# The row factors of a graph attention kernel, broadcast from DRAM in two transfers of two heads

### What is the reference?

```python
h = (x @ W).reshape(Bs, Ns, HEADS, OUT_F)
s_src = jnp.einsum('bnhd,dh->bnh', h, a_src)
s_dst = jnp.einsum('bnhd,dh->bnh', h, a_dst)
e = jax.nn.leaky_relu(s_src[:, :, None, :] + s_dst[:, None, :, :], negative_slope=0.2)
att = jnp.where(adj[..., None] > 0, e, MASK_VAL)
att = jax.nn.softmax(att, axis=2)
h_prime = jnp.einsum('bijh,bjhd->bihd', att, h)
# layer 2: the same with its own W_proj, attn_src and attn_dst
```

### What was edited?

`tbc` takes the pair of heads as an argument and moves two heads of the four. It is called twice in a row, where it was called once. The landing semaphores of the broadcast are doubled, one set for each pair; `gw` waits for that of its own pair, and `trow` waits for both before it overwrites the DRAM row three graphs later.

```diff
--- before.py
+++ after.py
@@ -193,7 +193,7 @@
         self.la = Landing([sem("s_la")])
         self.lx = Landing([sem(f"s_lx{k}") for k in range(NX)])
         self.lw = Landing([sem(f"s_lw{k}") for k in range(NS)], 2)
-        self.lt = Landing([sem(f"s_lt{k}") for k in range(NS)], 2)
+        self.lt = [Landing([sem(f"s_lt{q}{k}") for k in range(NS)], 2) for q in range(2)]
         self.lw3 = Landing([sem(f"s_lw3{k}") for k in range(NS)])
         self.lt3 = Landing([sem(f"s_lt3{k}") for k in range(NS)], 2)
         self.so = Landing([sem(f"s_so{k}") for k in range(NX)])
@@ -316,7 +316,7 @@
     def gvals(self, b, L): pass
     def grow(self, b, L): pass
     def trow(self, b, L): pass
-    def tbc(self, b, L): pass
+    def tbc(self, b, L, pr): pass
     def gw(self, b, L, c, i): pass
     def gpv(self, b, L, c, i): pass
     def gden(self, b, L, c): pass
@@ -1055,7 +1055,7 @@
         self.take(f"PG{jp}{i}", k.gpv[L].at(b, 3 * c + 2))
         self.wait_ge(*k.gtc[L].at(b, 0))
         self.wait_ge(*k.lm[0].at(b))
-        self.wait_ge(*k.lt.nth(b, L - 1))
+        self.wait_ge(*k.lt[pr].nth(b, L - 1))
         for h in range(2):
             u, hh = 2 * i + h, 2 * pr + h
             e.scalar_tensor_tensor(out=p[:, u, :], in0=s.T[hh], scalar=s.tcg[:, 1, hh, jt:jt + 1], in1=s.mT[:, jt, :],
@@ -1234,16 +1234,17 @@
         e, k, s = self.e, self.k, self.k.of(b)
         self.wait_ge(*k.spc[L].at(b, 0))
         if b >= NS:
-            self.wait_ge(*k.lt.nth(b - NS, L - 1))
+            for q in range(2):
+                self.wait_ge(*k.lt[q].nth(b - NS, L - 1))
         e.dma_start(k.t_d[b % NS, L].rearrange("h (t i) -> (h t) i", t=NT), s.tr[:, :]).then_inc(k.lw.of(b), 16)
 
     @step
-    def tbc(self, b, L):
+    def tbc(self, b, L, pr):
         e, k, s = self.e, self.k, self.k.of(b)
         self.wait_ge(*k.lw.nth(b, L - 1))
-        row = k.t_d[b % NS, L].rearrange("h i -> (h i)")
-        e.dma_start(s.g[:, :, :].rearrange("p h i -> p (h i)"),
-                    row[None, :].to_broadcast([128, 4 * N])).then_inc(k.lt.of(b), 16)
+        row = k.t_d[b % NS, L, 2 * pr:2 * pr + 2].rearrange("h i -> (h i)")
+        e.dma_start(s.g[:, 2 * pr:2 * pr + 2, :].rearrange("p h i -> p (h i)"),
+                    row[None, :].to_broadcast([128, 2 * N])).then_inc(k.lt[pr].of(b), 16)
 
     @step
     def rrow(self, b):
@@ -1700,12 +1701,14 @@
         b0, b1, b3, b4, b5 = it, it - 1, it - 3, it - 4, it - 5
         do.rbc(b5)
         do.trow(b3, 1)
-        do.tbc(b3, 1)
+        do.tbc(b3, 1, 0)
+        do.tbc(b3, 1, 1)
         do.store(b5)
         do.load(b1)
         do.masks_t(b1, 0)
         do.trow(b3, 2)
-        do.tbc(b3, 2)
+        do.tbc(b3, 2, 0)
+        do.tbc(b3, 2, 1)
         do.masks_t(b1, 1)
         do.loada(b0)
         do.rrow(b4)
```

### What did one profiled run look like?

One profiled execution on the slowest core, in us unless ns is written; L12 is line 12 of the kernel. 1 busy time (PEld: TensorE's weight loads), 2 busy tenths in 40 slices (PEclk: granted clock), 3 DMA queues, 4 the chain that ended last, 5 costly groups with the idle time before them and its releaser, 6 DMA issues.

```text
span 4087.4 us, 80874 instructions
## 1 busy us (share of the span) xinstructions
PE 3930.4 (96%) x33830; PEld 2065.8 (51%) x33892; DVE 3201.5 (78%) x6281; ACT 2121.0 (52%) x3297; POOL 352.2 (9%) x465
## 2 busy tenths in 40 slices
PE   5799999999999999999999999999999999999996
PEld 2345555455555455555455555455555455555553
DVE  6587778887778887778887778887778877778854
ACT  3455555655555654555554455555455554555532
POOL 0001001001000001000101000001000000100000
PEclk9899999999999999999999999999999999999997
DMA  3011211111211111211112111112211111111000
GB/s 109 32 32 58 58 53 37 43 43 58 58 51 39 41 44 58 58 48 42 32 53 58 58 46 44 32 53 58 58 39 48 32 55 58 58 38 42 22 32 32
DMA packets 212395, 195.29 MB, mean 48 GB/s; under 512 B 144448, under 2 KB 179008, under 8 KB 203584
## 3 DMA queue, kind: packets, MB, share of 16 engines
q1 hardware_dynamic: 212032, 190.12, 15.9%
HBM read 138.95 MB, written 17.56 MB: 38 GB/s over the span
## 4 chain that ended last, share of the span: by engine, by line
PE 88%; DVE 4%; DMA 3%; ACT 2%; issue 1%; POOL 1%; SPq 0%; POOLq 0%; DVEq 0%; ACTq 0%
PE M L445 11%; PE M L458 11%; PE O L496 10%; PE S L379 7%; PE S L553 6%; PE O L392 6%; PE M L522 6%; PE O L569 6%; PE O L511 5%; PE M L469 4%; PE M L435 3%; PE M L420 3%; PE O L404 3%; PE M L533 3%; PE M L610 2%; PE O L581 1%
## 5 line engine op out<-in xcount | busy, mean ns | idle before, releaser
L1061 DVE SCALAR_TENSOR_TENSOR PG<-g,tcg,mT 128x512 f32<-128x512 f32 x1024 | 705.7, 738 | 269.8 <-DMA g<-t_rows 233.3
L652 ACT ACTIVATE PP<-S,reach 128x1024 f32<-128x1024 f32 x512 | 544.9, 1112 | 332.4 <-PE S L379 282.0
L940 DVE TENSOR_TENSOR PP<-PP,mT 128x1024 f32<-128x1024 f32 x512 | 603.1, 1213 | 13.6 <-ACT PP L652 12.8
L496 PE MATMUL O<-PG,V 128*32 128x512 f32 x4096 | 525.0, 604 | 21.4 <-DVE PG L1061 21.4
L682 ACT ACTIVATE z<-x,nb,rs 128x256 f32<-128x256 f32 x384 | 202.5, 591 | 585.5 <-DVE nb L931 585.5
L445 PE MATMUL M<-hT,W 128*128 128x512 f32 x1024 | 459.3, 602 | 2.3 <-ACT hT L692 2.0
L458 PE MATMUL M<-W,H 128*128 128x256 f32 x2048 | 459.7, 378 | 0.0
L458 PEld LDWEIGHTS M<-W,H 128*128 128x128 f32 x2048 | 377.3, 189 | 71.7 <-issue 10.6
L771 ACT ACTIVATE PP<-S,sh 128x1024 f32<-128x1024 f32 x256 | 277.1, 1113 | 180.2 <-PE O L569 86.8
L1172 POOL TENSOR_SCALAR ve<-mv 128x4 f32<-128x4 f32 x192 | 87.5, 455 | 3153.6 <-DVE mv L899 2938.2
L949 DVE TENSOR_TENSOR Q<-PP 128x1024 f32<-128x1024 f32 x256 | 301.4, 1218 | 25.0 <-PE O L404 25.0
(11 more groups left out here) (134 smaller groups left out, 5091.8 us busy)
## 6 DMA issues: line engine op xcount, KB each, us to landing
g<-t_rows SPq DMA_DIRECT2D x64, 1024.0 KB, 4.7
adj<-adj_in SPq DMA_DIRECT2D x32, 1024.0 KB, 5.6
x<-x_in SPq DMA_DIRECT2D x32, 512.0 KB, 3.8
z<-t_rows SPq DMA_DIRECT2D x64, 256.0 KB, 3.9
out<-x SPq DMA_DIRECT2D x32, 512.0 KB, 2.9
W<-w_in SPq DMA_DIRECT2D x1, 3072.0 KB, 12.8
mT<-z SPq DMA_TRANSPOSE x128, 2.5
m<-V SPq DMA_TRANSPOSE x128, 2.5
```

The costliest lines, as they stand in the source:

```text
L496: m = e.matmul(k.O[0][r:r + 32, :], s.V[:, jt, 64 * hh + 32 * v:64 * hh + 32 * v + 32], p[:, u, :], start=(jt == 0), stop=(jt == NT - 1))
L652: e.activation(p[:, 2 * pair:2 * pair + 2, :], k.S[:, 2 * pair:2 * pair + 2, :], ACT.Exp, bias=k.reach[:, 7:8], scale=SC0).then_inc(k.e0.s ...
L940: e.tensor_tensor(p[:, 2 * pair:2 * pair + 2, :], p[:, 2 * pair:2 * pair + 2, :], s.mT[:, jt:jt + 1, :].to_broadcast([128, 2, N]), ALU.mul ...
L1061: e.scalar_tensor_tensor(out=p[:, u, :], in0=s.T[hh], scalar=s.tcg[:, 1, hh, jt:jt + 1], in1=s.mT[:, jt, :], op0=ALU.max, op1=ALU.mult).th ...
```

### How fast was the old version?

| | |
|---|---|
| median of three runs | 4099.08 us (4099.06 to 4100.69) |
| profiled execution | 4089.18 us, span 4087.4 us |
| TensorE matmuls (PE) busy | 3930.4 us, 96% |
| VectorE (DVE) busy | 3201.5 us, 78% |
| ScalarE (ACT) busy | 2121.0 us, 52% |
| GpSimd (POOL) busy | 352.2 us, 9% |
| DMA, mean over 16 engines | q1 15.9% of the span |
| chain that ended last | PE 88%, DVE 4%, DMA 3%, ACT 2%, issue 1%, POOL 1% |

### What did the forecast say?

The prediction took TensorE to bound the kernel: 3.6 us off at the ends and perhaps 1 in the middle, against 0.5 for issues, made about 4 us less (0.1%), so 4095 us, range 4087 to 4101.

### What happened to the run time?

New time over old: 0.9962, so close to no change.

The kernel with the change takes 4083.18 us (median of 5 runs, 4080.79 to 4092.60), against 4099.08 us (4091.86 to 4100.81) before on the same chip: a ratio of 0.9962, 95% interval 0.9951 to 0.9973. By the ratio that is 15.6 us, 0.38% (11.1 to 20.1 us by the interval). The profiled execution took 4080.79 us, its span is 4079.0 us.

What follows compares the result with a forecast made beforehand.

Steps and rivals of the forecast that it cites:

- That TensorE bounds the kernel, and that VectorE's wait for the broadcast is mostly harmless: Between 490 and 3700 us TensorE is busy 3174 of 3210 us; of VectorE's 233.3 us of waiting it saw 21.4.
- That the first two heads' half lands about 0.9 us sooner than the whole: Weight-row broadcast: 512 KB landed in 3.8 us, 1024 KB in 4.7, so the first half should come about 0.9 us sooner.
- That nobody waits for the second half: The second half lands one issue (0.35 us) later, but VectorE asks for it over 5.4 us of work after the first.
- That TensorE really waits for the broadcast only while the pipeline fills and drains, with 1 us for the iterations of the middle: Four broadcasts on the chain while filling and draining are what TensorE really waits for; the middle gives perhaps 1 us more.
- That the ends give 3.6 us: Filling and draining pipeline: four broadcasts on the chain, each 0.9 us shorter, take 3.6 us off.
- The 0.5 us against the change: On SyncE, mostly idle, 64 more issues and waits cost an estimated 0.5 us.
- The rival: Steady part: an exposed wait of 0.3 us in each of 32 iterations adds 10 us, to 4109; slower by over 0.2%: 0.05.

### Why was the prediction wrong?

The main cause of the 15.6 us is that in the steady part TensorE does wait for the row factors of layer 1, in those iterations in which they land late, and the first half lands 0.7 us sooner. Cutting layer 1's broadcast alone gave 11.0 us, layer 2's alone 4.5; cutting both but letting each block wait for both halves cost 22.1 us; leaving the transfers whole but issuing layer 1's without waiting for the row's store (it then read a row of the weight input, so only the time is of use) gave 18.4 us. In the traces, the iterations in which VectorE's first block of layer 1 stood waiting for its row lasted 15.7 us too long together before, and 6.9 after.

**That TensorE bounds the kernel, and that VectorE's wait for the broadcast is mostly harmless: right.** VectorE waited 233.3 us for it before and 207.0 after, 26 us less, while the time fell by 15.6. The largest part of that wait is layer 2's, 6.1 to 7.6 us in every iteration of the steady part (the 29 between the third and the last one's first feed-forward matmul), while TensorE is in the feed-forward matmuls. Cutting layer 2's broadcast took 18.4 us off VectorE's wait in the trace (214.9) and only 4.5 us off the time.

**That the first two heads' half lands about 0.9 us sooner than the whole: nearly right.** Where VectorE stood waiting for layer 2's row (29 iterations), the median from the issue to its first block was 4.75 us for 1024 KB (4.38 to 4.93) and 4.01 us for the first 512 KB (3.80 to 4.36): 0.74 us. The Trainium skill, "DMA: Bandwidth & Descriptors", section "Anatomy of one DMA — SWDGE (gpsimd) path", fits a transfer's time as 2.0 us plus its bytes over 436 GB/s, for transfers issued from GpSimd. By that an estimate is 4.4 us for 1024 KB and 3.2 for 512, a difference of 1.2 us; the trace agrees that halving the bytes takes off far less than half of the time, but it shows 0.74 us, and the measurement decides.

**That nobody waits for the second half: right, where a block asks only for its own.** With every block waiting for both, the last landed 5.27 us (median) after the first issue, 0.52 us behind one whole transfer, where one issue (0.35 us) had been forecast.

**That TensorE really waits for the broadcast only while the pipeline fills and drains, with 1 us for the iterations of the middle: this step failed.** In its place the two traces show 5.7 us less in the 29 iterations of the middle, and cutting layer 1's broadcast alone gave 11.0 us by the timed runs. The 1 us came from a window of 1000 to 3000 us in which TensorE's listed wait for the blocks was 4.7 us in 6 waits, and from one iteration that happened to be a good one. Two things were missed. First, each such wait costs the iteration more than its own length: with 1.34 us listed, one iteration lasted 124.21 us where an undisturbed one lasts 122.00, and the products behind the wait took 0.56 us longer, as blocks and weight loads still came late. Second, the chain of waits of before held six broadcasts of layer 1 between 1343 and 2942 us, with slow stores of the row ahead of five of them; the prediction counted only the four at the ends. By the listed waits alone the middle was worth 5 us or so, while the 16 iterations of that window together last 15.5 us longer than undisturbed ones, and the 29 of the whole steady part 23.1.

**How thin the slack is.** From the first feed-forward matmul of one iteration to that of the next, undisturbed iterations last 122.00 us; what 29 of them took over 29 x 122.00 is called over the floor here. In an undisturbed iteration before, layer 1's broadcast is issued 44.52 us in and lands 4.75 us later, at 49.27; VectorE comes to it at 49.36. There is 0.09 us to spare, before anything is late. With the first half at 44.52 + 4.01 = 48.53 there is 0.83 us; with both halves, at 49.79, it would be late by 0.43 us in every iteration (landings by the medians of layer 2). In that kernel's trace no iteration is shorter than 122.34 us. The third column of the table is what the iterations lost in which the first block of layer 1 stood waiting for the row, and their number. The times follow the landing, in either direction:

| when layer 1's row lands, against before | over the floor, 29 iterations | of it where the first block waited for the row | broadcasts in the chain's middle | change of time |
|---|---|---|---|---|
| issued 1.0 to 2.9 us sooner, whole | 7.0 us | 1.1 us, 1 | 0 | -18.4 us |
| first half, 0.74 us sooner, layer 1 alone | 11.8 us | 6.0 us, 8 | 2 | -11.0 us |
| first half, both layers (the change) | 17.5 us | 6.9 us, 9 | 2 | -15.6 us |
| as before, layer 2 alone cut | 18.8 us | 12.7 us, 11 | 8 | -4.5 us |
| as before | 23.1 us | 15.7 us, 12 | 6 | 0 |
| both halves, 0.52 us later | 39.1 us | 32.2 us, 23 | 16 | +22.1 us |

Each count comes from one profiled execution, and they scatter: the change with both layers cut has 17.5 us where layer 1 alone has 11.8, though by the timed runs it gains more. What they lost to layer 1's row is nearly the same, 6.9 and 6.0 us; the rest is other lateness, told below. The measured times carry the table's reading, and the third column goes with them.

**That the ends give 3.6 us: about right in size.** The two traces give 0.5 us at the start and 2.2 at the end. Part of what cutting layer 2's broadcast alone gave (4.5 us, interval 1.2 to 8.2) lies there, part isn't settled. The 0.5 us against the change, for 64 more issues on SyncE, were isolated by no run.

**The rival, that the halves expose a wait of 0.3 us in each iteration and cost 10 us, didn't come about**, but the kernel in which the blocks wait for both halves shows that such a price is real: 22.1 us over before, by a landing that is half a microsecond later.

**What the rest over the floor is made of.** Layer 3 stores a row of reciprocal denominators to DRAM too and reads it back (z<-t_rows), from 37 us of the iteration on, and these broadcasts are on the chain as well: seven in the middle before. In one such iteration (from 2404.73) the chain has

```profile
2441.59 2.57 DMA t_rows<-z
...
2444.82 3.90 DMA z<-t_rows
```

and VectorE's timeline, where L1124 is its product with the denominators,

```profile
2448.81 1.22 DVE L1124 TENSOR_TENSOR hT<-g,z 128x1024 f32<-128x1024 f32 x1 [1.99 <-DMA z<-t_rows]
...
2454.83 4.05 DVE L1061 SCALAR_TENSOR_TENSOR PG<-g,tcg,mT 128x512 f32<-128x512 f32 x6
```

Layer 1's row is there in time, but VectorE comes to its blocks at 50.10 us and not at 49.36, without a wait for the row, and the iteration lasts 123.68 us. Six iterations before had such a slow store in layer 3 (2.4 to 3.2 us, else 1.3 to 1.4), and they lost 6.9 of the 23.1 us. Five after the change lost 7.1 of 17.5: it doesn't touch them. With layer 1's row early, five lost 4.0 of the 7.0 that are left. No run changed layer 3's row, so that this is what it costs is read from the traces and not shown by an experiment.

### What carries over to other kernels?

Where a list of waits shows few waits of the busiest engine on a transfer, look at the length of every iteration, not at one, and at what the late ones share; a transfer that lands within a tenth of a microsecond of its use in a good iteration costs time in every iteration in which it is later than that (12 of 29 here). Cutting such a transfer pays through its first piece only, and only if the consumer waits for that piece alone: the pieces together land later than the whole did. Before cutting, see whether the issue itself can be made sooner: an issue 1.0 to 2.9 us sooner, of a whole transfer, was worth 18.4 us here, though in a kernel that read another row.

### What did the runs show of the hardware?

The store of layer 1's row (8 KB to DRAM) lands in 1.34 to 1.40 us in most iterations, and in 1.9 to 3.3 in nine of 29 before and eight of 29 after, largely the same ones (the 5th, 10th, 13th, 18th, 23rd and 26th in both, counted from the first feed-forward matmul as 0). In layer 1, a packet of an instruction queue started within eight of the nine slow stores of before and seven of the eight of after; of the others within three of 20 and one of 21. The DMA view of the stretch from such a store's issue to its landing (1339.8 to 1343.2 us: packets, MB, share of 16 engines):

```profile
q8 instruction: 1, 0.02, 2.6%
q1 hardware_dynamic: 32, 0.01, 1.3%
```

Layer 2's stores seem to speak against it, as only two of the nine slow ones of before hold the start of such a packet. But a packet takes about 1.05 us (median of q8), and in the seven others one had started 0.2 to 0.5 us ahead of the store's issue. Counted by packets in flight between issue and landing, 23 of the 24 slow stores of the steady part before (layers 1, 2 and 3; over 1.8 us) had one, and 5 of the 63 others; in the six kernels measured here 119 of 122, and 38 of 400. That would go with program loading taking its turn on the same DMA engines, at points of the program that don't move from run to run. It remains an association. The Trainium skill, "Runtime: NRT & Kernel Launch", section "Instruction fetch mechanics", says that each engine's instructions are refilled in blocks of 16 KiB over a DMA queue of the sequencer; the trace agrees, with 268 packets and 4.39 MB on the instruction queue q8, 16.4 KB each. No run here took this traffic away.

One broadcast of 1024 KB, at 1586.94 us, took 6.98 us instead of 4.75, after a store that was on time (1.38 us). It cost its iteration 2.21 us, as much as the slowest stores did. One instruction packet lies in it, but so it does in seven other broadcasts of layer 1 behind punctual stores, which took 4.5 to 5.2 us. The place recurs: in the same iteration the whole transfer took 6.41 us with layer 2 alone cut, and the first half 5.37 us after the change. Why it is slow stays open.
